# Expert results added into the output itself, adds ordered by expert, and groups prepared further ahead of their blocks

## What was changed

Block results are added to `out` directly, to which `S` is stored too; `acc_dram` and the copy at its end are gone, and unused rows of the last blocks name a real row and add zero. The adds count on two semaphores, for even and odd blocks. An add always waits for the add two blocks before; it waits for the add of the block before in group 0, at a group's first block, and where the two blocks have different experts. That is read from a third column of the block table, by a register load on GpSimd. `BLK0` goes from 31 to 40, the stages have other steps (for the later groups the places come 13 steps ahead of the group's first block where they were 9 ahead of it, and the loads run 5 ahead of the blocks), and the block table and the scatter have stages of their own. Two inverse roots can share one pass, and `xTg` has four buffers for two.

```diff
-BLK0 = 31
-AT = [dict(scale=0, bias=1, stats=2, stats_b=3, root=4, norm=5, gamma=6, beta=7, neg=8, pos=9, add=10, columns=11,
-           again=12, again_b=13, root2=14, second=15, first_expert=16, second_expert=17, shares=18, places=19),
-      dict(scale=5, bias=5, stats=15, stats_b=15, root=20, norm=20, gamma=21, beta=22, neg=23, pos=24, add=25, columns=26,
-           again=26, again_b=27, root2=28, second=29, first_expert=31, second_expert=32, shares=33, places=34),
-      dict(scale=20, bias=20, stats=29, stats_b=30, root=33, norm=33, gamma=34, beta=34, neg=35, pos=35, add=35, columns=38,
-           again=38, again_b=39, root2=39, second=40, first_expert=42, second_expert=43, shares=44, places=45)]
-for begin in (36, 50, 64, 78):
-    AT.append(dict(scale=begin, bias=begin + 1, stats=begin + 2, stats_b=begin + 3, root=begin + 4, norm=begin + 5, gamma=begin + 7,
-                   beta=begin + 8, neg=begin + 9, pos=begin + 10, add=begin + 10, columns=begin + 13, again=begin + 13, again_b=begin + 14,
-                   root2=begin + 15, second=begin + 16, first_expert=begin + 18, second_expert=begin + 19, shares=begin + 20,
-                   places=begin + 21))
+BLK0 = 40
+AT = [dict(scale=0, bias=1, stats=2, root=4, norm=5, gamma=6, beta=7, neg=8, pos=9, add=10, store=11, columns=11, again=12, root2=14,
+           second=15, first_expert=16, second_expert=17, shares=18, places=19, scatter=19, table=19),
+      dict(scale=5, bias=5, stats=15, root=20, norm=20, gamma=21, beta=22, neg=23, pos=24, add=25, store=26, columns=26, again=26,
+           root2=28, second=29, first_expert=30, second_expert=30, shares=31, places=31, scatter=31, table=40),
+      dict(scale=20, bias=20, stats=32, root=33, norm=33, gamma=35, beta=36, neg=37, pos=38, add=38, store=43, columns=43, again=43,
+           root2=44, second=45, first_expert=46, second_expert=47, shares=48, places=48, scatter=49, table=49)]
+for begin in (50, 64, 78, 92):
+    AT.append(dict(scale=begin - 10, bias=begin - 9, stats=begin - 8, root=begin - 6, norm=begin - 2, gamma=begin, beta=begin + 1,
+                   neg=begin + 2, pos=begin + 3, add=begin + 4, store=begin + 8, columns=begin + 7, again=begin + 7, root2=begin + 8,
+                   second=begin + 9, first_expert=begin + 10, second_expert=begin + 11, shares=begin + 12, places=begin + 12,
+                   scatter=begin + 13, table=begin + 13))
+AT[3].update(scale=34)
+THIRDS = ((0, 1, 2), (3, 4), (5, 6))
 STEPS = BLK0 + NBLK + 2
...
-    acc_dram = nc.dram_tensor("acc_dram", [NP_ + P, D], F32).ap()
-    acc_tiles = acc_dram[0:NP_, :].rearrange("(t p) d -> p t d", p=P)
...
-            def copy_out(engine, half):
-
-                engine.wait_ge(added, 16 * NBLK)
-                for g in range(GRP):
-                    lo = g * TG * P + half * (TG * P // 2)
-                    rows = slice(lo, lo + TG * P // 2)
-                    engine.dma_start(out[rows, :].rearrange("(a b) d -> a (b d)", b=4), acc_dram[rows, :].rearrange("(a b) d -> a (b d)", b=4)).then_inc(copied, 16)
+            def block_added(engine, b):
+
+                engine.wait_ge(added[b % 2], 16 * (b // 2 + 1))
...
                 def store_x1(g):
                     x1_complete(sp, g)
-                    sp.dma_start(acc_tiles[:, g * TG:(g + 1) * TG, :], S[:, g % 3, :, 0:D]).then_inc(x1_out[g % 3], 16)
+                    sp.dma_start(out_tiles[:, g * TG:(g + 1) * TG, :], S[:, g % 3, :, 0:D]).then_inc(x1_out[g % 3], 16)
...
                 def fill_pads():
                     sp.wait_ge(table_ready, GRP)
                     for e in range(NX):
                         sp.load(row_reg, pads_i[0:1, e:e + 1])
                         at = sp.snap(row_reg, min_val=0, max_val=NX * REGION)
-                        sp.dma_start(x_sorted[bass.ds(at, P), :], x_sorted[NX * REGION:NX * REGION + P, :]).then_inc(pads_out, 16)
+                        sp.dma_start(x_sorted[bass.ds(at, P), :], S[:, 1 + e // TG, e % TG, 0:XW]).then_inc(pads_out, 16)
 
                 def load_block(b):
                     g, k = stage_of(b)
                     if b == 0:
-                        sp.wait_ge(pads_out, 32)
+                        sp.wait_ge(spare_out, 16)
                     if k == 0:
                         sp.wait_ge(scattered, 32 * TG * (g + 1))
                         sp.wait_ge(table_ready, g + 1)
                         if g == GRP - 1:
-                            sp.wait_ge(pads_out, 16 * (NX + 2))
+                            sp.wait_ge(pads_out, 16 * NX)
                     if b >= XB:
-                        sp.wait_ge(added, 16 * (b - XB + 1))
+                        block_added(sp, b - XB)
...
-                    for g in groups_at(n - 1, "add"):
+                    for g in groups_at(n, "store"):
                         store_x1(g)
...
-                copy_out(sp, 0)
-                sp.wait_ge(copied, 16 * 2 * GRP)
+                for u in range(3):
+                    sp.wait_ge(x1_out[u], 16 * len([g for g in range(GRP) if g % 3 == u]))
+                for b in (NBLK - 2, NBLK - 1):
+                    block_added(sp, b)
...
                 def add_block(b):
                     g, k = stage_of(b)
+                    if k == 0:
+                        pool.wait_ge(table_ready, g + 1)
+                        x1_stored(pool, g)
                     pool.wait_ge(y_ready, b + 1)
-                    if k == 0:
-                        x1_stored(pool, g)
-                    if b:
-                        pool.wait_ge(added, 16 * b)
+                    if b >= 2:
+                        block_added(pool, b - 2)
+                    if b and (k == 0 or g == 0):
+                        block_added(pool, b - 1)
+                    elif b:
+                        least = 16 * ((b - 1) // 2)
+                        hold(pool, added[(b - 1) % 2], pool.value_load(btab[k:k + 1, g, 2:3], min_val=least, max_val=least + 16), pool_passed)
                     nc.gpsimd.indirect_dma_start(
-                        out=acc_dram, out_offset=bass.IndirectOffsetOnAxis(ap=xb[:, b % XB, D + 1:XW].bitcast(I32), axis=0),
-                        in_=yb[:, b % YB, :], in_offset=None, compute_op=ALU.add).then_inc(added, 16)
+                        out=out, out_offset=bass.IndirectOffsetOnAxis(ap=xb[:, b % XB, D + 1:XW].bitcast(I32), axis=0),
+                        in_=yb[:, b % YB, :], in_offset=None, compute_op=ALU.add).then_inc(added[b % 2], 16)
 
                 for n in range(STEPS):
                     b = block_of(n - 1)
...
                     for g in groups_at(n, "shares"):
                         name_tokens(g)
                     for part in range(5):
-                        for g in groups_at(n - part, "places"):
+                        for g in groups_at(n - part, "scatter"):
...
                 def y_out_of_bank(b):
                     act.wait_ge(y_done, b + 1)
                     if b >= YB:
-                        act.wait_ge(added, 16 * (b - YB + 1))
+                        block_added(act, b - YB)
...
-                copy_out(act, 1)
...
+                def row_root(norms):
+                    dve.drain()
+                    for g, norm in norms:
+                        if norm == 1 and g:
+                            dve.wait_ge(xn2_ready, TG * g)
+                        if norm == 0 and g:
+                            dve.wait_ge(n1_done, TG * g)
+                    which = slice(0, 2) if len(norms) == 2 else slice(norms[0][1], norms[0][1] + 1)
+                    inverse_root(nc, meanvar[:, which, :, 1], roots[:, :, which, :], root_i[:, which, :], rstd[:, which, :])
...
+                    before_k, same, half_k, least = (pair[:, k:k + 1] for k in range(4))
...
+                    if g:
+                        nc.vector.tensor_scalar(before_k, kcol[:], -1.0, None, ALU.add)
+                        dve.drain()
+                        nc.vector.tensor_scalar(full, ends, before_k, None, ALU.is_le)
+                        dve.drain()
+                        nc.vector.tensor_reduce(same, full, AX.X, ALU.add)
...
+                    if g:
+                        nc.vector.tensor_tensor(same, same, expert, ALU.is_equal)
+                        nc.vector.tensor_scalar(least, half_k, 16.0, float(16 + 16 * ((BASE[g] - 1) // 2)), ALU.mult, ALU.add)
...
+                    if g:
+                        nc.vector.scalar_tensor_tensor(out=btab[:, g, 2:3], in0=same, scalar=-16.0, in1=least, op0=ALU.mult, op1=ALU.add)
...
-                    for g, j in pairs_at(n, "columns"):
+                    for g, j in tiles_at(n, "columns")[0:2]:
...
-                    for g, j in pairs_at(n, "columns"):
+                    for g, j in tiles_at(n, "columns")[2:]:
+                        columns(g, j)
+                    for g, j in tiles_at(n, "columns"):
```

(93 more changed lines are left out.)

## The computation

```python
x = x + gnn(layernorm(x), ...)            # attention over edges, LayerNorm, PReLU
z = layernorm(x)                          # 6250 x 256
topk_vals, topk_idx = top_k(z @ Wg + bg + bias, 2)
topk_w = softmax(topk_vals)
h = relu(z @ W1[e] + b1[e])               # 256 -> 512, for each chosen expert e
y = h @ W2[e] + b2[e]                     # 512 -> 256
x = x + sum over the 2 chosen e of topk_w * y
```

## The kernel as it stood

| | before |
|---|---|
| time, median of 3 runs | 1903.37 us (1898.09 to 1908.88) |
| the profiled execution: its time / its span | 1905.33 us / 1903.7 us |
| TensorE busy, all / from 1300 to 1400 / from 1700 to 1800 us | 1299.7 / 69.91 / 85.62 us |
| GpSimd busy, all / from 1300 to 1400 / from 1700 to 1800 us | 1064.4 / 42.03 / 41.81 us |
| VectorE busy, all / from 1300 to 1400 / from 1700 to 1800 us | 1078.3 / 47.29 / 27.21 us |
| granted TensorE clock, mean | 0.84 |

### Its profile

One profiled execution on the slowest core, in us unless ns is written; L12 is line 12 of the kernel. 1 busy time (PEld: TensorE's weight loads), 2 busy tenths in 40 slices (PEclk: granted clock), 3 DMA queues, 4 the chain that ended last, 5 costly groups with the idle time before them and its releaser, 6 DMA issues. The chain is left out here.

```text
span 1903.7 us, 29401 instructions
## 1 busy us (share of the span) xinstructions
PE 1299.7 (68%) x7123; PEld 1035.9 (54%) x7124; DVE 1078.3 (57%) x2381; ACT 383.2 (20%) x1013; POOL 1064.4 (56%) x1024
## 2 busy tenths in 40 slices
PE   0845556666777677778877883347776868679990
PEld 0733445445555556566666663236565757567770
DVE  7665545656566666666776777745554646342220
ACT  0730000000000000000000001234343525244440
POOL 0027777777777777777777750442526263543331
PEclk9977878878887878888898996578888879799995
DMA  6235555555555455554555558424525353543335
GB/s 197 78 109 154 152 142 161 160 151 138 154 161 154 143 150 160 153 155 138 154 162 152 138 150 303 151 70 86 119 54 131 56 115 54 111 81 76 59 54 151
DMA packets 154973, 249.35 MB, mean 131 GB/s; under 512 B 37008, under 2 KB 104465, under 8 KB 153832
## 3 DMA queue, kind: packets, MB, share of 16 engines
q0 software_dynamic: 62016, 135.73, 29.6%
q1 hardware_dynamic: 79474, 84.29, 14.4%
q10 hardware_dynamic: 13334, 27.83, 4.4%
HBM read 193.65 MB, written 61.68 MB: 134 GB/s over the span
## 5 line engine op out<-in xcount | busy, mean ns | idle before, releaser
L655 POOL DMA_INDIRECT msg<-h_src_table,idx x784 | 761.7, 972 | 247.2 <-issue 247.2
L875 PE MATMUL ps_agg<-msg,sel_e 128*128 128x260 f32 x2336 | 646.1, 442 | 73.4 <-DVE sel_e L773 73.4
L875 PEld LDWEIGHTS ps_agg<-msg,sel_e 128*128 128x128 f32 x2336 | 511.4, 223 | 186.6 <-DVE sel_e L773 91.5
L1100 POOL DMA_INDIRECT acc_dram<-yb,xb x105 | 167.9, 1599 | 336.0 <-ACT yb L1180 174.8
L749 DVE TENSOR_TENSOR msg<-msg,ps_w 128x2048 f32<-128x2048 f32 x98 | 223.4, 2280 | 0.3 <-ACT ps_w L665 0.3
L773 DVE SCALAR_TENSOR_TENSOR sel_e<-ps_col,block_base,dst_f 128x1024 f32<-128x1024 f32 x146 | 187.2, 1282 | 35.8 <-issue 35.8
L665 ACT ACTIVATE ps_w<-score 128x32 f32<-128x32 f32 x98 | 19.7, 201 | 905.4 <-DVE score L743 905.4
L1404 DVE TENSOR_TENSOR xTl<-ps_x,xTh 128x256 fp32r<-128x256 f32 x105 | 44.4, 423 | 254.2 <-ACT xTh L1174 254.0
L852 PE MATMUL ps_tab<-node_parts,sel_n 128*128 x1168 | 51.4, 176 | 196.1 <-DVE sel_n L716 189.0
L716 DVE TENSOR_SCALAR sel_n<-row_b,node_id 128x1024 bf16<-128x1024 int16 x146 | 69.5, 500 | 182.1 <-issue 177.3
L1089 POOL DMA_INDIRECT x_sorted<-xn,slot_i x98 | 120.2, 1226 | 71.8 <-DVE slot_i L1349 43.4
(11 more groups left out here) (196 smaller groups left out, 1754.9 us busy)
## 6 DMA issues: line engine op xcount, KB each, us to landing
row_b<-dst SPq DMA_DIRECT2D x98, 256.0 KB, 3.6
xb<-x_sorted SPq DMA_DIRECT2D x105, 129.0 KB, 2.1
msg<-h_src_table,idx POOLq DMA_INDIRECT x784
h<-in_W ACTq DMA_DIRECT2D x32, 256.0 KB, 3.5
w_dram<-w2s SPq DMA_DIRECT2D x32, 256.0 KB
h_src_table<-hs SPq DMA_DIRECT2D x7, 910.0 KB, 4.2
xs<-in_x SPq DMA_DIRECT2D x7, 896.0 KB, 5.7
acc_dram<-S SPq DMA_DIRECT2D x7, 896.0 KB, 4.1
```

The lines of the kernel that those rows point to most:

```text
L655: nc.gpsimd.indirect_dma_start(out=msg[u][:, r, :], out_offset=None, in_=table, in_offset=bass.IndirectOffsetOnAxis(ap=idx[:, u, r:r + 1], ...
L875: m = nc.tensor.matmul(ps_agg[:, slot, 0:ROW], sel_e[:, slot, r, :], msg[u][:, r, :], start=r == 0, stop=r == ET - 1)
L1100: nc.gpsimd.indirect_dma_start(out=acc_dram, out_offset=bass.IndirectOffsetOnAxis(ap=xb[:, b % XB, D + 1:XW].bitcast(I32), axis=0), in_=yb ...
```

## Forecast, written ahead of the run

From about 1286 us on, TensorE would set the end if fed, but it waits for rows, residual adds and VectorE. Savings of 25 + 50 + 15 + 5 less 17 give 78 us: 1903 - 78 = 1825 us, range 1788 to 1862 us.

## On the chip

Faster: a run takes 4.6% less time than it did.

The kernel takes 1815.78 us (median of 4 runs, 1814.59 to 1817.24); the kernel before, on the same chip, 1903.47 us. The ratio is 0.954 (95% interval 0.9511 to 0.9568): 87.7 us less. The profiled executions have spans of 1903.7 and 1815.0 us, 88.7 us apart.

What follows compares the result with a forecast made beforehand.

Steps and rivals of the forecast that it cites:

- The copy: After the last block, copying acc_dram to the output and its wait cost 28 us; about 25 us of that go.
- Block rows in time: From about 1286 us on, TensorE waits 60.6 us for rows not scattered in time; 50 us of that go.
- The residual add into S: TensorE waits 37.2 us for it; adds start earlier relative to their use but behind scatters, so 15 us go.
- Adds two in flight: Letting half of GpSimd's waits for earlier adds (147.8 us) overlap is worth 5 us in the last stretch.
- The later start: First block comes after about five more VectorE passes of 2.03 us, with root, statistics and waits: 17 us added.
- the strongest way to a slower kernel: First block 60 us later, GpSimd still pace-maker in the middle groups, only the copy won: about 1925 us.
- The register load before each add: On GpSimd, before the adds: takes under 1 us, mostly under an add in flight.

## Review

### Why the forecast held, and which of its steps did not

The main cause of the 88 us is the new order of steps: with the new steps alone (results still copied at the end, adds one at a time) the kernel took 0.9765 of the time before, 45 us less, and with everything else kept but the steps put back it lost 43 us. Two adds in flight are worth 25 us (measured by putting single adds back), and the missing copy at the end 15 us by time, 20 us by the traces. The three sum to 83 us, near the 87.7 us measured.

The steps were only tried as a whole, so which of them matters most is not shown. In the kernel before two things held up the loads of block rows on the sync engine (columns: line waited on, what for, us in total, times, longest us; 1240 to 1720 us):

```profile
SPq L1019 <- DMA S<-in_x: 116.4, 5, 26.0
SPq L994 <- DMA x_sorted<-xn,slot_i: 35.7, 5, 19.2
```

The first is the store of a group's `S`, ahead of the loads in the same order, which waits for the residual add; the second is the wait for a group's scatters. Neither wait is left in the kernel after, where the store has a later step and the scatters come sooner. For five of TensorE's waits for block rows (24.0, 11.6, 2.6, 1.5 and 2.2 us) the load was issued 0.5 to 1.1 us after a group's last scatter had landed; for the last three of them the store, too, was issued only 2.7 to 3.3 us before the load.

The forecast was 1825 us, of 78 us less, and 1816 us came. The total held; the terms did not all. Read from the two traces, the five things that the forecast priced came to 48 us of its 78: the copy 20.3, the rows 36.8, the adds 24.3, less 10.7 for the residual add and 22.8 for the later start. Two things that it gave no share, TensorE's waits for VectorE's `xTl` (22.4 us) and its matmuls (19.5 us less), made up for that (small waits take 1 us back), so that the total came out near is in part luck.

- **The copy, 25 us forecast:** right in kind, too large. In the trace before, the last add starts at 1876.48 us, and the copy was issued at 1880.24 us, not at 1875.7: the landing that the forecast took for the last add's was the last but one's. So 23.5 us followed the last add, and 3.2 us still follow it now. The two lines of that trace (start us, us, instruction, idle time before):

```profile
1876.48 1.55 POOL L1100 DMA_INDIRECT acc_dram<-yb,xb  x1 [2.94 <-DMA acc_dram<-yb,xb]
1880.24 4.53 SPq L1003 DMA_DIRECT2D out_x<-acc_dram  x7
```

- **Block rows in time, 50 us forecast:** right in kind, too large. TensorE's waits for rows between blocks 0 and 70 went from 54.3 to 17.5 us, 36.8 us less. With the old steps put back and adds still overlapped they were 52.3 us, so the steps did it. The forecast counted on 60.6 us of waits for late scatters, but 11.1 of them were a wait behind the filling of the pads (the unused rows of the last blocks), which the change doesn't remove, and 6.3 came in the last blocks. After the change 15.5 us are such a wait behind the pads, and 2.0 us are left of the others; that reading is from the traces only.
- **The residual add into S, 15 us less forecast:** wrong, TensorE's wait for it (a transfer that adds the input x to `S`) rose from 37.2 to 47.9 us. The step that failed is "the residual adds start earlier relative to their use". By the table of steps (`AT`) they don't: in groups 3 to 6 the residual add (`add`) stands three steps ahead of TensorE's first use of its result (`columns`) before the change and after it. Nor are these steps a lead, as GpSimd, as the forecast itself had said, issues the residual add behind scatters, and is then some three blocks behind TensorE, in both kernels (results copied by ScalarE and added by GpSimd: 32 and 29 at 1461.69 us before, 45 and 42 at 1513.70 us after). In groups 4 to 6 before, GpSimd issued it 0.9 us after TensorE had begun to wait for it; in groups 3 to 6 after, between 0.9 us before that and 4.1 us after it; and the transfer then takes a median of 8.6 us (before) or 9.8 us (after) to land. One group of the kernel before (start us, us, instruction, idle time before):

```profile
1461.69 1.78 POOL L1081 DMA_DIRECT2D S<-in_x  x1
1470.51 1.12 PE L1486 MATMUL ps_q<-ident,S 128*128 128x128 f32 x4 [9.76 <-DMA S<-in_x]
```

and one of the kernel after:

```profile
1513.70 2.40 POOL L1081 DMA_DIRECT2D S<-in_x  x1
1523.72 1.11 PE L1519 MATMUL ps_q<-ident,S 128*128 128x128 f32 x4 [13.91 <-DMA S<-in_x]
```

With that one instruction put three of GpSimd's steps sooner the wait vanished and the kernel took 25 us less (ratio 0.9411 for 0.954). The Trainium skill, "DMA: Bandwidth & Descriptors", section "SWDGE vs HWDGE vs iDMA", says that a transfer that accumulates is issued from GpSimd; so it shares one order with adds and scatters, and all five of this trace stand there.

- **Adds two in flight, 5 us forecast:** mis-sized, 25 us. The step that failed is that blocks 4.45 us apart are a pace "which TensorE hardly beats". TensorE needs 3.88 us a block: with two adds in flight blocks 70 to 104 took 129.1 us, TensorE busy for 128.3 of them, and 147.6 us with single adds. On top, single adds were 14 us behind at the last block, now 3 us. That nothing was won in the middle groups was right (6 us of the loss with single adds lie there). The pace could be read in the trace before: from block 74 to block 89 ScalarE copied the results 3.88 us apart (three of them, start us, us, instruction, idle time before),

```profile
1753.00 0.47 ACT L1180 ACTIVATE yb<-ps_y,xb 128x256 f32<-128x256 f32 x1 [0.64 <-PE ps_y L1555]
1756.88 0.47 ACT L1180 ACTIVATE yb<-ps_y,xb 128x256 f32<-128x256 f32 x1 [0.63 <-PE ps_y L1555]
1760.77 0.47 ACT L1180 ACTIVATE yb<-ps_y,xb 128x256 f32<-128x256 f32 x1 [0.65 <-PE ps_y L1555]
```

while the adds fell from 3.2 to 13.9 us behind their results. Only from there on, with the four buffers for results full, did TensorE go at the pace of the adds.

- **The later start, 17 us forecast:** 22.8 us, right in kind. It pays for itself: blocks 0 to 70 took 66.9 us less. A start 60 us later, with only the copy won, which the forecast named as the strongest way to a slower kernel, did not come.
- **Left out of the forecast's sum:** TensorE's waits for VectorE's `xTl`, read at 34.1 us but given no share, fell to 11.7 us, again with the steps (37.0 us with the old ones). And the matmuls between blocks 0 and 70 took 19.5 us less, at a granted clock of 0.89 for 0.84. The last blocks show 1.00, that is 2.4 GHz, in both kernels. The Trainium skill, "Perfetto Trace Analysis", section "Matmul Optimizations", says that TensorE's power follows its use and asks for matmuls back to back; the rows agree in kind, with 0.84 and 0.89 where waits of up to 24.0 and 15.5 us break the matmuls, and 1.00 in the last blocks, where no wait is longer than 2.6 us before and 0.7 us after.
- **The register load before each add** was held for less than 1 us, mostly hidden. An add that waits for nothing else started 0.74 us after ScalarE began its copy of the result in the kernel before (1665.35 to 1666.09 us) and 1.85 us after it now (1621.22 to 1623.07 us). The adds of blocks 2 to 5 of the same trace, which read no register, start 0.75 us after it, so the 1.1 us are those of the load and the wait on its value. They are more than held, and not hidden in such a case; they are inside the 25 us net.

That an add has to wait for one that may touch the same rows, at all, is what the Trainium skill states in "DMA: Bandwidth & Descriptors", section "Two DMAs through the same engine are not ordered": only a completed transfer's semaphore orders two of them. No run here took a needed wait away.

### What to carry to other kernels

Before pricing a serial wait, look for a stretch in which the other engine runs at its own pace: adds 4.45 us apart looked equal to the matmuls in the last 40 us, where the adds held the matmuls back, and 100 us before that the same trace shows the matmuls at 3.88 us a block. When one stage becomes faster, look at what else stands in the same engine's order; here the scatters, issued earlier, did not stop being in the way of the residual add, and three steps in a table were worth 25 us. Changes that act in different stretches of a span (middle, last blocks, end) add up, and cutting the span at the same events in both traces shows each by itself.

### What the runs showed of the hardware

A residual add of 896 KB from memory into on-chip buffers, accumulating and issued by GpSimd, took a median of 8.6 us to land in the kernel before and 9.8 us in the kernel after, where plain loads of 896 KB from the same tensor, issued by the sync engine at earlier points of the kernel after, took 4.9 us (two of them) and 6.2 us (seven). GpSimd's indirect scatters of 128 rows mostly took 0.97 us each, and 1.6 to 2.6 us now and then when adds and scatters followed each other without a break (adds then up to 3.0 us), which made its steps up to 8.4 us long where the sum of the short ones is 5.7 us (an add of 1.6 us, three scatters of 0.97 us, and four gaps of 0.30 us).
